# Projections of the first attention in split bf16, their second weight set after the first maxima, and constants moved on VectorE

### Which function is being tuned?

```python
def _L0_attn_ref(x, Wq, bq, Wk, bk, Wv, bv):
    q = (x @ Wq.T + bq).reshape(B, T, N_HEADS, HEAD_DIM)
    k = (x @ Wk.T + bk).reshape(B, T, N_KV_HEADS, HEAD_DIM)
    v = (x @ Wv.T + bv).reshape(B, T, N_KV_HEADS, HEAD_DIM)
    ...
    scores = jnp.einsum('bgkqd,bkld->bgkql', q, k) * SCALE
    scores = jnp.where(causal, scores, jnp.float32(-jnp.inf))
    w = jax.nn.softmax(scores, axis=-1)
    out = jnp.einsum('bgkql,bkld->bgkqd', w, v)
    ...
x = x + _L0_attn_ref(_layernorm(x, axis=-1), L0_attn_Wq, ...)
x = x + _L0_xattn_ref(_layernorm(x, axis=-1), ctx_4096, ...)   # product of quantised matrices
x = x + _L0_ffn_ref(_layernorm(x, axis=-1), L0_ffn_W, L0_ffn_b)
x = x + _L1_attn_ref(...); x = x + _L1_xattn_ref(...); x = x + _L1_ffn_ref(...)
```

### What does the change do?

The weights of the first attention and its normalised input are each split into a bf16 high half, copied by ScalarE, and a bf16 low half, the float32 value less the high one, made by VectorE or GpSimd. Each float32 matmul of the projections becomes three bf16 matmuls (high by high, high by low, low by high). Set 0 is projected chunk by chunk for both row tiles in turn; set 1 is projected between the three maxima of the first group, in portions of 2, 4 and 4 items, and its halves are made by ScalarE and GpSimd ahead of the first four pieces. VectorE clears fewer columns of its operands; the arithmetic on the quantisation scales moves to the item `("split", 4)` and the slope constants and `fold` to `("quantise_w", 0)`. Pieces from 6 on wait for the last projection, since the new halves lie in their place.

```diff
@@ -90,18 +90,28 @@
             return ([("low_k", s)] if new else []) + [("low_q", g)]
         return ([("turn_k", s)] if new else []) + [("turn_q", g)]
-    order += whole(("project", 0, 0)) + whole(("project", 0, 1)) + prepare(0, "split") + prepare(0, "low")
+    if na > 1:
+        order += [("part", ("project", 0, t), c) for c in range(C) for t in range(T)] + [("project", 0, t) for t in range(T)]
+    else:
+        order += whole(("project", 0, 0)) + whole(("project", 0, 1))
+    order += prepare(0, "split") + prepare(0, "low")
     if na > 1:
         order += prepare(1, "split") + prepare(1, "low")
-    order += whole(("project", 1, 0)) + extras.get("first", []) + prepare(0, "turn")
+    else:
+        order += whole(("project", 1, 0))
+    order += extras.get("first", []) + prepare(0, "turn")
     if na > 1:
         order += prepare(1, "turn")
     order += extras.get("second", [])
-    last = ("project", 1, 1)
-    for r in range(3):
-        order += [("max", 0, r)] + parts(last)[r:r + 1]
-    order += parts(last)[3:] + [last]
-    if na == 1:
+    if na > 1:
+        fills = whole(("project", 1, 0)) + whole(("project", 1, 1))
+        for r, (a, b) in enumerate(((0, 2), (2, 6), (6, 10))):
+            order += [("max", 0, r)] + fills[a:b]
+    else:
+        last = ("project", 1, 1)
+        for r in range(3):
+            order += [("max", 0, r)] + parts(last)[r:r + 1]
+        order += parts(last)[3:] + [last]
         order += prepare(1, "split") + prepare(1, "low") + whole(("project", 2, 0))
     order += [("turn_m", 0)] + (prepare(1, "turn") if na == 1 else []) + extras.get("start", [])
     for g in range(G):
@@ -147,8 +157,8 @@
 A0_EXTRAS = {
-    "first": [("split", 0), ("split", 1)],
-    "second": [("split", 2), ("split", 3)],
+    "first": [("w0", 0)],
+    "second": [("w0", 1), ("split", 0), ("split", 1), ("split", 2), ("split", 3)],
     (0, 0): [("split", 4)], (0, 1): [("split", 5)], (1, 1): [("quantise_ctx", 0)],
     (1, 3): [("quantise_ctx", 1), ("split", 6)], (2, 0): [("weight_abs",), ("quantise_ctx", 2)],
     (2, 1): [("colsum",), ("weight_sum",), ("split", 7)], (2, 3): [("quantise_w", 0)],
@@ -222,6 +232,7 @@
         HIGH = sb("HIGH", [P, PIECES * PIECE], BF16)
         LOW = sb("LOW", [P, PIECES * PIECE], BF16)
         CXTH, CXTL = (w[:, 0:2 * PIECE].rearrange("p (c n) -> p c n", c=C) for w in (HIGH, LOW))
+        W0H, W0L = (w[:, 6 * PIECE:].rearrange("p (s c n) -> p s c n", s=2, c=C) for w in (HIGH, LOW))
         WH, WL = (w[:, 2 * PIECE:].rearrange("p (m c n) -> p m c n", m=2, c=C)[:, ::-1] for w in (HIGH, LOW))
         late = HIGH[:].bitcast(F32)
@@ -237,7 +248,7 @@
         VH, VL = (kv[:, n * part:(n + 1) * part].bitcast(BF16).rearrange("p (k h d) -> p k h d", k=KT_N, h=KVH)
                   for n in (0, 1))
         KTH, KTL = (kv[:, n * part:(n + 1) * part].bitcast(BF16).rearrange("p (h k) -> p h k", h=KVH) for n in (2, 3))
-        W0 = kv[:, 0:2 * C * D].rearrange("p (s c m f) -> p s c m f", s=2, c=C, m=4)
+        W0 = kv[:, 0:2 * C * D].rearrange("p (s c n) -> p s c n", s=2, c=C)
         CXN = kv[:, 4096:4096 + CT * D]
         STG = kv[:, 6144:6144 + STAGES * PIECE].rearrange("p (s n) -> p s n", s=STAGES)
         FW = kv[:, 10240:10240 + C * D]
@@ -550,16 +562,15 @@
                         _, st, t = filled
                         nw = na + 2
                         if s is a0:
-                            pe.wait_ge(s.w_in[st], 16)
-                            if st == 0 and c >= C // 2:
-                                pe.wait_ge(s.w_rest, 16)
-                            mm = nc.tensor.matmul(TB[b][:, 0:nw * P].rearrange("p (m f) -> p m f", m=nw),
-                                                  XT[:, c, t * P:(t + 1) * P], W0[:, st, c, :, :], start=(c == 0),
-                                                  stop=(c == C - 1))
+                            pe.wait_ge(*w0_split(st, c))
+                            pe.wait_ge(xt_low, t + 1)
+                            mm = split_product(TB[b][:], XTH[:, c, t * P:(t + 1) * P], XTL[:, c, t * P:(t + 1) * P],
+                                               W0H[:, st, c], W0L[:, st, c], c == 0, c == C - 1)
                         else:
                             pe.wait_ge(w1_low, st + 1)
-                            pe.wait_ge(xt_low, t + 1)
+                            pe.wait_ge(xt_low, T + t + 1)
                             w = W1P[st].rearrange("p a (c f) -> p a c f", c=C)
                             mm = split_product(TB[b][:, 0:nw * P], XTH[:, c, t * P:(t + 1) * P],
                                                XTL[:, c, t * P:(t + 1) * P], w[:, 0, c], w[:, 1, c], c == 0, c == C - 1)
@@ -693,7 +704,32 @@
                     pe.wait_ge(w_abs, 1)
                     nc.tensor.matmul(TB[b][:, 0:1], ones[:], wab[:], start=True, stop=True).then_inc(w_sum, 1)
+        W0_DVE = (0, 2, 3)
+        def w0_split(st, c):
+            if st == 0:
+                return (w0_low_dve, W0_DVE.index(c) + 1) if c in W0_DVE else (w0_low_pool, 1)
+            return w0_low_pool, 2 + c // 2
+        def w0_chunks(st, i):
+            return (st, slice(i, i + 1)) if st == 0 else (st, slice(2 * i, 2 * i + 2))
+        def w0_split_high(act, st, i):
+            act.wait_ge((a0.w_rest if st == 0 and i >= C // 2 else a0.w_in[st]), 16)
+            at_ = w0_chunks(st, i)
+            nc.scalar.copy(W0H[:, *at_], W0[:, *at_]).then_inc(w0_high, 1)
+        def w0_split_low(eng, engine, st, i, done):
+            eng.wait_ge(w0_high, i + 1 if st == 0 else C + i + 1)
+            at_ = w0_chunks(st, i)
+            engine.tensor_tensor(W0L[:, *at_], W0[:, *at_], W0H[:, *at_], ALU.subtract).then_inc(done, 1)
         def split_high(act, n):
+            if n >= 6:
+                act.wait_ge(*a0.proj(G // a0.na * T))
             act.wait_ge(piece_in[n % STAGES], 16 * (n // STAGES + 1))
             nc.scalar.copy(HIGH[:, n * PIECE:(n + 1) * PIECE], STG[:, n % STAGES, :]).then_inc(piece_high, 1)
@@ -763,6 +799,8 @@
                     g = item[1]
                     act.wait_ge(*s.att_turned(g + 1))
                     nc.scalar.copy(ATT[:, g, :], TB[s.bank(item)][:, 0:T * P]).then_inc(s.att.sem, 1)
+                elif kind == "w0":
+                    w0_split_high(act, 1, item[1])
                 elif kind == "split":
                     split_high(act, item[1])
                 elif kind == "split_w":
@@ -786,6 +824,8 @@
             for item in s.order:
                 if item[0] == "key_norm":
                     kv_pool(pool, [("proj_k", item[1])])
+                elif item[0] == "w0":
+                    w0_split_low(pool, nc.gpsimd, 1, item[1], w0_low_pool)
                 elif item[0] == "split":
                     split_low(pool, item[1])
                 elif item[0] == "split_w":
@@ -876,6 +916,10 @@
                         f0 = (g % na) * 2 * P + (g // na) * P
                         nc.vector.tensor_tensor(X[:, :, f0:f0 + P], X[:, :, f0:f0 + P], osc[:], ALU.add
                                                 ).then_inc(s.done.sem, 1)
+                elif item == ("split", 4):
+                    quant_scales(dve, steps)
+                elif item == ("quantise_w", 0):
+                    positions(dve, steps)
                 elif item == ("quantise_ctx", 1):
                     dve.wait_ge(ctx_q, 1)
                     nc.vector.tensor_scalar(CXN, CXN, 0.0, ROUND, ALU.max, ALU.add).then_inc(ctx_q, 1)
@@ -1104,6 +1148,30 @@
             return S[2 * half][0:ROWS, HALVES[half][1]]
         block = ctx.enter_context(nc.Block())
+        def quant_scales(dve, steps):
+            dve.wait_ge(scales_in, 16)
+            steps.mark(nc.vector.reciprocal(qsr[:, 0:1], qs[:, 0:1]))
+            steps.mark(nc.vector.reciprocal(qsr[:, 1:2], qs[:, 2:3]))
+            steps.mark(nc.vector.tensor_scalar(qc[:, 0:1], qs[:, 1:2], -1.0, 128.0, ALU.mult, ALU.add))
+            steps.mark(nc.vector.tensor_scalar(qc[:, 3:4], qs[:, 3:4], -1.0, 128.0, ALU.mult, ALU.add))
+            steps(nc.vector.tensor_tensor(qc[:, 2:3], qs[:, 0:1], qs[:, 2:3], ALU.mult))
+            steps.mark(nc.vector.tensor_scalar(qc[:, 1:2], qc[:, 0:1], qc[:, 3:4], float(D), ALU.mult, ALU.mult))
+            nc.vector.tensor_copy(qsr[:, 1:2], qsr[:, 1:2]).then_inc(qs_ready, 1)
+        def positions(dve, steps):
+            dve.wait_ge(consts, 4)
+            alb = albf[:, 0, :].rearrange("p (t h) -> p t h", h=HG)
+            for j in range(HG):
+                slope = float(np.float32(1.0) / np.power(np.float32(2.0), np.float32((j + 1) * 8.0 / 32)))
+                steps.mark(nc.vector.tensor_scalar(alb[:, :, j], posk[:], slope, None, ALU.mult))
+            steps.wait()
+            for a in range(3):
+                steps(nc.vector.tensor_copy(albb[:, a, :], albf[:, 0, :]))
+                steps(nc.vector.tensor_tensor(albf[:, 0, :], albf[:, 0, :], albb[:, a, :], ALU.subtract))
```

(59 more changed lines are left out.)

### What did one profiled run look like?

How to read it: one execution, slowest core, us unless ns; L and a number is a source line. 1 busy time by engine, 2 the same in 40 slices (tenths; PEclk the granted TensorE clock), 3 DMA queues, 4 the chain that set the end, 5 groups by cost and what they waited for, 6 DMA issues and landing times.

```text
span 325.6 us, 5791 instructions; the slowest of 8 cores (317.8 to 325.6 us)
## 1 busy us (share of the span) xinstructions
PE 291.5 (90%) x2262; PEld 156.7 (48%) x2262; DVE 186.3 (57%) x383; ACT 164.7 (51%) x331; POOL 86.6 (27%) x87
## 2 busy tenths in 40 slices
PE   7978799897669888869899999999979999999985
PEld 2424344444234445435454455655446665666643
DVE  3554876794579885554554304527536766666222
ACT  1144554455264672444365572545937667767411
POOL 3126260350733966312002220370400000000000
PEclk9978979999789999787999999999999999999999
DMA  6675899500000000000054000933003669323000
GB/s 171 187 286 176 295 340 337 188 2 1 0 2 0 0 3 1 2 0 0 2 187 203 1 2 7 372 129 140 1 1 131 258 192 317 129 102 124 4 0 16
DMA packets 7513, 35.08 MB, mean 108 GB/s; under 512 B 1342, under 2 KB 1726, under 8 KB 4798
## 3 DMA queue, kind: packets, MB, share of 16 engines
q1 hardware_dynamic: 7486, 34.71, 30.9%
HBM read 34.58 MB, written 0.13 MB: 107 GB/s over the span
## 4 chain that ended last, share of the span: by engine, by line
PE 55%; DVE 18%; issue 12%; ACT 6%; DMA 4%; POOL 4%; SPq 1%; POOLq 0%; DVEq 0%; ACTq 0%
PE turn L910 4%; DMA qs<-in_m_scales 4%; PE turn L912 4%; PE turn L911 4%; PE turn L556 3%; PE turn L1348 3%; PE pair L603 3%; PE turn L587 3%; PE pair L612 2%; PE pair L628 2%; PE pair L680 2%; PE acc L1415 2%; DVE nmax L852 2%; PE acc L653 2%; PE pair L633 2%
## 5 line engine op out<-in xcount | busy, mean ns | idle before, releaser
L754 ACT ACTIVATE room<-pair 128x768 f32<-128x768 f32 x32 | 25.7, 811 | 35.8 <-PE pair L633 35.8
L852 DVE TENSOR_REDUCE nmax<-pair 128x4 f32<-128x1024 f32 (+1 forms) x24 | 29.4, 1224 | 22.9 <-PE pair L612 22.8
L702 POOL TENSOR_TENSOR LOW<-kv,HIGH 128x1024 bf16<-128x1024 f32 x10 | 21.9, 2210 | 50.9 <-ACT HIGH L698 50.9
L1574 ACT ACTIVATE room<-pair,xnb,cq 128x768 f32<-128x768 f32 x16 | 16.0, 997 | 13.2 <-DVE xnb L1788 13.2
L910 PE MATMUL turn<-HIGH 128*128 128x512 bf16 x48 | 19.1, 398 | 0.9 <-DVE osc L871 0.9
L556 PE MATMUL turn<-kv,XT 128*128 128x512 f32 x32 | 17.6, 694 | 2.6 <-DVE room L816 2.3
L1246 POOL TENSOR_TENSOR cq<-ssq,neghalf 128x2 f32<-128x2 f32 x8 | 5.6, 703 | 51.0 <-DVE ssq L1777 51.0
L911 PE MATMUL turn<-LOW,HIGH 128*128 128x512 bf16 x48 | 18.9, 393 | 0.0
L912 PE MATMUL turn<-HIGH,LOW 128*128 128x512 bf16 x48 | 18.8, 391 | 0.0
L1017 POOL TENSOR_SCALAR ssk<-ssk 128x4 f32<-128x4 f32 x12 | 2.8, 233 | 58.4 <-ACT room L978 57.8
L587 PE MATMUL turn<-identb,room 128*128 128x128 bf16 x176 | 13.7, 227 | 5.0 <-DVE room L816 2.1
(11 more groups left out here) (277 smaller groups left out, 700.3 us busy)
## 6 DMA issues: line engine op xcount, KB each, us to landing
room<-in_x_wq SPq DMA_DIRECT2D x8, 1024.0 KB, 6.6
room<-in_x_wo SPq DMA_DIRECT2D x8, 1024.0 KB, 6.7
kv<-in_wkv SPq DMA_DIRECT2D x8, 512.0 KB, 16.5
room<-in_a_w SPq DMA_DIRECT2D x4, 768.0 KB, 16.6
kv<-in_a_w SPq DMA_DIRECT2D x2, 512.0 KB, 7.5
kv<-in_a_w SPq DMA_DIRECT2D x1, 1024.0 KB, 15.2
kv<-in_ctx_t SPq DMA_DIRECT2D x2, 512.0 KB, 15.7
kv<-in_ctx_n SPq DMA_DIRECT2D x1, 1024.0 KB, 9.3
```

The costliest lines, as they stand in the source:

```text
L702: nc.gpsimd.tensor_tensor(LOW[:, n * PIECE:(n + 1) * PIECE], STG[:, n % STAGES, :], HIGH[:, n * PIECE:(n + 1) * PIECE], ALU.subtract).then ...
L754: nc.scalar.activation(PE32[:, q % RING], pair[f % 2][:].rearrange("p (h k) -> p h k", h=2)[:, :, 0:WID], ACT.Exp).then_inc(s.exps.sem, 1)
L852: nc.vector.tensor_reduce(dst, pair[f % 2][:].rearrange("p (e x k) -> p e x k", e=2, k=w), AX.X, ALU.max, negate=True).then_inc(s.max.sem, 1)
```

### How long did it take before?

| What | Value |
|---|---|
| Median of 2 runs | 326.19 us (325.74 to 326.64) |
| The profiled execution's own time | 327.4 us |
| Its span on the slowest core | 325.6 us |
| TensorE busy | 291.5 us (90%) |
| VectorE busy | 186.3 us (57%) |
| ScalarE busy | 164.7 us (51%) |
| GpSimd busy | 86.6 us (27%) |
| Chain that ended last: TensorE, VectorE, ScalarE | 55%, 18%, 6% |
| In that chain, the load of the scales | 4% of the span, 12.06 us from 3.05 us on |
| Slope constants and `fold` on VectorE | 15.83 to 18.23 us |
| Granted TensorE clock, 10 to 17 us; 20 to 24.5 us; 24.5 to 32.3 us; 32.3 to 36 us | 1.00; 0.58; 0.81; 1.00 |

### What did the forecast say?

The prediction took a serial start to bound the kernel: project set 0, add bias, split, transpose, take maxima. 326.2 - 3.0 (earlier maxima) + 1.7 (constants) = 324.9 us, put at 324.4 for catch-up in the tail; range 320.8 to 327.6.

### What happened to the run time?

The kernel now needs 1.0% more time.

The changed kernel takes 1.0102 times the time of the kernel before (95% interval 1.0075 to 1.0129): 328.6 us median of 22 runs, against 325.1 us median of 21. The forecast was a gain of 1.8 us; the change costs 3.3 us by this ratio (1.02% of 325.1), and 3.5 us by the medians. The profiled execution took 328.8 us, with a span of 327.0 us on its slowest core.

A forecast was written before the change was run, and what follows sets the result against it.

The forecast's parts named there:

- The first bias would be added 2.5 us earlier: Serial start: set 0 in bf16 needs about 5.3 us instead of 7.1, ends near 16 us; VectorE's bias some 2.5 us earlier.
- The last transposes ahead of the first maxima would come 5 us earlier, and the transposed maxima be ready 3.0 us earlier: First group: transposes at 19.5 to 20 us instead of 24.63; transpose of the maxima at 31.3 us instead of 34.3.
- The constants would cost 1.7 us: Last group: 2.4 us of slope constants on VectorE before the copy of its maxima, 0.7 us idle ahead: 1.7 us lost.
- The tail might catch up 0.5 us: Behind the last group's copy: part of the constants' 1.7 us loss may be caught up, so 324.4 us instead of 324.9.
- Two smaller steps: Arithmetic on the scales falls into an idle gap; pieces, about 3 us later, have slack; neither adds to the sum.
- The forecast's way to slower: First group: set 1's 24 matmuls at 0.43 us eat the 3.0 us gain, VectorE's loss stays: 328 us; no separate chance.

### Why the forecast of a small gain was wrong

**The outcome.** The kernel became 1.0% slower, 3.3 us of 325.1, mainly because the slope constants that were moved on VectorE now stand in front of the copy for which the last group waits. At the normalisation behind the first attention the traced cores are on the mean 4.2 us behind those of the kernel before. The constants cost 2.8 us of this: 1.6 us of wait (1.41 to 3.03 us from the last evacuation of values to the copy) and 1.2 us of TensorE at the lower clock behind it (11.20 to 12.38 us). Another 1.8 us went to one VectorE instruction that GpSimd blocked, against a gain of 0.6 us at the start. With the constants moved back ahead of VectorE's list in the changed kernel, 2.7 us came back there, and the mean span of the cores fell by 1.6 us on the same chip. With the constants made a second time in the kernel before, at the new place, 3.0 us were lost there, and the mean span grew by 2.9 us.

**The first bias would be added 2.5 us earlier: mis-sized, 0.6 us.** Set 0 ended near 16 us, as forecast (16.2 us on the mean). But the forecast compared this with one core of the kernel before, the slowest, which had waited longest for the scales and added the first bias at 18.26 us. In that execution the eight cores did so between 15.04 and 18.26 us. Over the cores of the traces the mean went from 16.5 to 15.9 us, and the latest core of an execution from 18.3 to 18.0 us.

**The last transposes ahead of the first maxima would come 5 us earlier, and the transposed maxima be ready 3.0 us earlier: the step that failed.** The transposes came 2.7 us earlier (20.6 instead of 23.3 us on the mean), and so did the first maximum (22.9 instead of 25.6 us). The transpose of the maxima came 1.2 us later (32.3 instead of 31.2 us), not 3.0 us earlier. Of the 4.2 us between the two, 3.1 lie in the starting point: the 34.3 us from which the forecast counted were those of one late core, in an execution whose granted clock was 0.81 for part of that time, and the mean of 14 cores is 31.2 us. The other 1.0 us lies in the changed kernel, 32.3 us instead of 31.3. With all eight chunks of the second weight set between the maxima, the time from the first maximum to the split of the last one grew from 5.2 to 7.2 us, which had been reckoned with. What had not been seen is the last instruction of this stretch, a subtraction of 128x16 on VectorE, which took 2.07 us instead of 0.23 on every core traced of the changed kernel. GpSimd was making low halves just then, in subtractions of 2.1 us each. With GpSimd made to wait for this subtraction, it took 0.23 us, and the copy of the maxima came at 30.7 us instead of 33.0. That is 1.2 us ahead of the kernel before (31.8 us), still less than half of the 3.0.

The stall could have been read from the trace of the kernel before, where the same subtraction of the second group took about 2.08 us beside the same work of GpSimd on all 14 cores. There it doesn't stand in the chain of waits, as TensorE was still busy with the product with the values. The change brought GpSimd's work beside the first group's maxima, for which TensorE waits.

The Trainium skill, in "SBUF — State Buffer", section "Who interferes with whom", says that a VectorE instruction with two SBUF inputs contends with a GpSimd instruction that reads SBUF, and that one with at most one SBUF input, outside certain modes, does not. The traces agree: the subtraction of 128x16 has both inputs in SBUF and took 2.07 us, while the addition of the bias, one input in PSUM and one in SBUF, took 0.68 us beside the same GpSimd work.

**The constants would cost 1.7 us: right in the wait, short in the clock.** The wait grew by 1.6 us. That TensorE, after idling for 2.4 us instead of 0.8, runs matmuls behind it at 1.2 GHz (granted clock 0.50, where it had been 1.00) was left out. The clock fell there on 15 of 16 traced cores of the changed kernel and on 1 of 14 of the kernel before. It is 1.2 us more on the mean.

**The tail might catch up 0.5 us: not shown.** In the traces the second attention, which the change doesn't touch, went from 83.3 to 81.5 us on the mean. It takes 80.8, 82.3 or 85.0 us on a core, by whether low stretches of the clock fall into it. But seven of the nine longer ones of the kernel before stand in one execution. In the spans on record for more cores, 82 of the kernel before and 220 of the changed one, the means are 4.4 us apart (319.4 and 323.7 us), about the 4.2 us lost up to the normalisation. So what was won back there may well be the chance of that execution. Two smaller steps held: the two stages between the first and the second attention differ by 0.1 us, and the stretch with the arithmetic on the scales, from the copy of the first maxima to that of the second, grew by 0.2 us only.

**Is it that one instruction, or the clock?** The forecast's way to slower was a second weight set wholly at 1.2 GHz. That isn't what happened: on the slowest core its matmuls came every 0.22 us but for the first two. That it would have given 328 us, close to the measured 328.6, is luck. But the blocked instructions could not simply be taken away either. With GpSimd held until the first group's maxima were split, three other VectorE instructions took 1.4 to 2.3 us, and the stretch to the second group's copy grew from 9.7 to 13.9 us. With GpSimd held until the second group's maxima and the constants early, none was blocked before that point, but TensorE then waited 2.9 us for the low halves. Nor was anything gained at the second group, whose copy came 9.5 us behind the first, against 9.6. This kernel took 325.4 us, the changed one 328.2 us on the same chip. Constants early alone gave 327.5 us there. With four runs of each, the 0.7 us between these last two are not clear of the spread of the runs (325.7 to 330.5 us); the mean of all cores fell by 1.6 us. Between constants early alone and GpSimd held as well, the mean did not move (321.7 and 321.8 us).

### What carries over to other kernels?

Before moving small work on an engine out of an idle start, look at what its list does at the new place: 2.4 us of constants are cheap where nobody waits, and cost 2.8 us in front of a copy for which TensorE stands still, wait and lower clock together. When work is added to GpSimd, look for short VectorE instructions with two SBUF inputs on the critical path beside it: a 0.2 us instruction then takes as long as what is left of the one on GpSimd. That is no loss where TensorE is busy anyway, so look at who waits for it. And read an early wait from all cores and from a second execution: the slowest core is no measure of what all of them wait for.

### What did the runs show of the hardware that was not expected?

- A VectorE subtraction of 128x16 takes 0.23 us alone and 2.07 us beside GpSimd subtractions of 2.1 us; a multiplication of 128x1 took 1.36 us. Maxima read from PSUM keep their 1.22 us beside the same work. Even a cast of 128x16 with one SBUF input took 0.20 us in one place and 0.84 us in another, beside GpSimd.
- Holding GpSimd back moves the collisions: with it held behind the first maxima, three VectorE instructions that take 1.0 us together elsewhere (0.15, 0.42 and 0.42 us) took 5.8 us (1.36, 2.26 and 2.15 us).
- Behind an idle time of 2.4 us on TensorE the clock fell to 1.2 GHz on 15 of 16 cores, and the stretch behind it took 12.2 to 13.5 us instead of 11.1. Behind one of 0.8 us at the same place it fell on 1 of 14 cores, and on 2 of 16 of the changed kernel with the constants early.
- The second attention took 80.8, 82.3 or 85.0 us on a core, with the same instructions; one of the long ones has a granted clock of 0.78, 0.79 and 0.64 in the three windows of six microseconds from 130 to 148 us of the span.
